# A local-attention and gated feed-forward layer: scores formed once in fp32 and turned, instead of twice, on a four-step schedule

**Profile.** One profiled execution on the slowest core, in us unless ns is written; L12 is line 12 of the kernel. 1 busy time (PEld: TensorE's weight loads), 2 busy tenths in 40 slices (PEclk: granted clock), 3 DMA queues, 4 the chain that ended last, 5 costly groups with the idle time before them and its releaser, 6 DMA issues. The chain is left out here.

```text
span 2732.6 us, 46204 instructions
## 1 busy us (share of the span) xinstructions
PE 2448.5 (90%) x15788; PEld 1242.6 (45%) x15788; DVE 2109.5 (77%) x3000; ACT 1440.6 (53%) x2053; POOL 797.6 (29%) x572
## 2 busy tenths in 40 slices
PE   4799889988999879999999999978889999998887
PEld 2555555555555532222222222235555555555554
DVE  3777777777878559998999899457777777778784
ACT  2455445544454443776767677745445544454543
POOL 3333333333323252121212121033333333324230
PEclk8999999999999987999999999989999999999998
DMA  5111111111111034121212111011111111111111
GB/s 125 39 42 29 37 29 41 29 38 29 36 31 33 11 106 67 29 50 28 51 29 49 29 49 26 1 33 36 37 29 41 29 37 29 41 30 32 32 31 31
DMA packets 155648, 104.61 MB, mean 38 GB/s; under 512 B 104230, under 2 KB 131152, under 8 KB 153232
## 3 DMA queue, kind: packets, MB, share of 16 engines
q1 hardware_dynamic: 120976, 72.52, 11.6%
q0 software_dynamic: 32656, 29.30, 4.9%
q10 hardware_dynamic: 1904, 1.31, 0.2%
HBM read 34.87 MB, written 8.65 MB: 16 GB/s over the span
## 5 line engine op out<-in xcount | busy, mean ns | idle before, releaser
L1474 DVE TENSOR_REDUCE att_neg_half<-psum 128x1 f32<-128x512 f32 x1024 | 654.8, 684 | 29.4 <-PE psum L1375 26.8
L1449 ACT ACTIVATE att_probs<-psum 128x1024 f32<-128x1024 f32 x512 | 496.8, 1023 | 241.4 <-PE psum L1398 239.6
L981 POOL TENSOR_TENSOR f_rot<-f_rot 128x1024 f32<-128x1024 f32 x128 | 301.0, 2352 | 1022.7 <-DVE f_rot L836 1022.7
L986 POOL TENSOR_TENSOR f_diag<-f_neg_max,ident 128x1024 bf16<-128x1024 f32 x128 | 300.8, 2361 | 128.8 <-DVE f_neg_max L865 128.8
L717 ACT ACTIVATE f_log_ss<-f_ssc 128x16 f32<-128x16 f32 x128 | 27.9, 218 | 572.8 <-DVE f_ssc L845 572.8
L573 PEld LDWEIGHTS psum<-f_q_pad,f_k_blk 128*128 128x128 f32 x2048 | 268.9, 191 | 36.9
L1398 PE MATMUL psum<-Q,K 96*128 96x512 bf16 x1024 | 270.7, 386 | 11.4 <-issue 10.7
L525 PE MATMUL psum<-wqkv,f_hT 128*128 128x512 f32 (+1 forms) x512 | 250.7, 613 | 26.6 <-DMA f_hT<-xs 17.8
L1409 PE MATMUL psum<-att_probs,att_vq 128*9 128x512 f32 x2048 | 271.4, 602 | 0.6 <-ACT att_probs L1449 0.6
L573 PE MATMUL psum<-f_q_pad,f_k_blk 128*128 128x128 f32 x2048 | 269.9, 275 | 0.0
L857 DVE CAST f_q_rnd<-f_q_pad 128x1024 bf16<-128x1024 f32 x128 | 88.5, 691 | 192.3 <-ACT f_q_pad L731 192.3
(11 more groups left out here) (159 smaller groups left out, 4061.7 us busy)
## 6 DMA issues: line engine op xcount, KB each, us to landing
f_v_mix<-f_v_cur SPq DMA_DIRECT2D x256, 130.0 KB, 2.2
f_k_blk<-f_k_blk SPq DMA_DIRECT2D x128, 128.0 KB, 2.3
Q<-qk_parts POOLq DMA_DIRECT2D x16, 576.0 KB, 2.3
K<-qk_parts POOLq DMA_DIRECT2D x48, 192.0 KB, 9.1
f_hT<-xs SPq DMA_DIRECT2D x64, 128.0 KB, 2.5
qk_parts<-prj_parts SPq DMA_DIRECT2D x16, 256.0 KB, 4.7
Qm<-qk_parts POOLq DMA_DIRECT2D x40, 64.0 KB, 2.2
Km<-qk_parts POOLq DMA_DIRECT2D x80, 32.0 KB, 2.4
```

Source lines behind the costliest of these rows:

```text
L981: nc.gpsimd.tensor_tensor(rot[b][:, :], rot[b][:, :], rot2[b % 2][:, :], ALU.add).then_inc(add_done, 1)
L986: nc.gpsimd.tensor_tensor(diag[b % 2][:, :, :, :], neg_max[:, b, :].rearrange("p (j w) -> p w j", w=2).unsqueeze(3).broadcast_to([P, 2, PA ...
L1449: nc.scalar.activation(probs[u % 2][:, 2 * e:2 * e + 2, :], e_slot(e), ACT.Exp, scale=float(DH) ** -0.5).then_inc(e_done, 1)
L1474: last = nc.vector.tensor_reduce(neg_half[:, q.slot(ahead), row, kc:kc + 1], bank[:, :], AX.X, ALU.max, negate=True)
```

**Old kernel.**

| quantity | value |
|---|---|
| median time, three runs | 2729.31 us |
| the profiled execution: its own time, its span | 2734.27 us, 2732.6 us |
| busy share PE (TensorE), DVE (VectorE), ACT (ScalarE), POOL (GpSimd) | 90%, 77%, 53%, 29% |
| 60 to 500 us (first FFN phase): PE busy, DVE, ACT, POOL | 392.06, 337.39, 211.58, 157.33 us of 440 |
| 1000 to 1900 us (binarised attention): PE, DVE | 842.49, 775.27 us of 900 |
| 2000 to 2690 us (second FFN phase): PE, DVE, ACT, POOL | 625.23, 522.31, 335.24, 229.97 us of 690 |
| 350 to 950 us: feed-forward tiles, by the 44 evictions of attention outputs (4 a turn) | 11 turns in 600 us |
| mean of one, per batch: rotate L831, and L836 twice | 1217 ns, 677 ns each |
| sums of squares L841, scaling by the norms L851 (both DVE) | 1208, 1380 ns |
| roundings L857, L860 (DVE) | 691, 552 ns |
| addition in the rotation L981, diagonal L986 (both POOL) | 2352, 2361 ns |
| exponential of 1024, L750; squares of 1024, L703 (ACT) | 1017, 1023 ns |
| projection of q and k for one batch, L525 (PE), at 616.07 us | 1.88 us |
| divide: L871 and L874 (DVE); turned outputs of two batches, L596 (PE), at 612.47 us | 202 and 691 ns; 1.89 us |
| one record of the outputs L588 (PE) at 606.64 us; at 610.70 us, just after a wait of 2.85 us | 0.22 us; 0.32 us |

**Reference program.**

```python
def _layer(x, wqkv, qs, ksc, wo, lg, lb, w1, b1, w2, b2):   # 8 heads of 64, window 64
    h = shift_token(x)
    q, k, v = split(h @ wqkv)                 # 128 -> 3 x 512, to heads
    q, k = l2norm(q) * qs, l2norm(k) * ksc
    q, k = rotary_xpos(q, k)
    sim = q_window @ (window before, window)  # scores of 64 queries and 128 keys, * 8
    sim = where(mask, -max, sim)
    o = softmax(sim) @ v_windows
    x = x + o @ wo
    h = layernorm(shift_token(x)) * lg + lb
    a, g = split(h @ w1 + b1)
    return x + (a * gelu(g)) @ w2 + b2
x = x + 0.5 * ffn(layernorm(x)); x = x + attention(layernorm(x)); x = x + 0.5 * ffn(layernorm(x))
```

**Change tried.** It touches the FFN phases and the masks that they use. The scores are formed once, in fp32, with the queries on the partitions: two mask products and sixteen products of a 64 x 64 block of queries with 128 keys, in place of eight bf16 and eight fp32 products of 128 x 128. VectorE takes the maximum and subtracts it, ScalarE takes one exponential of 1024 columns in place, TensorE turns the probabilities in eight transposes, and ScalarE copies them out of PSUM for the products with the values. GpSimd scales q and k by their norms and clips the sums of squares, which VectorE did; the roundings on VectorE and the diagonals on GpSimd go. The turn is cut in four steps. Step 0 of tile n projects batch 3, turns q and k and forms scores of batch 1, and turns the probabilities and finishes the outputs of batch 0; each later step does the same one batch further on, with parts of the feed-forward tile between. On VectorE a step is: rotate, sums, maximum and subtraction, divide (with the additions and gates of f between).

```diff
+        qkT = [sb(f"qkT{b}", [P, 2, PAIRS, 3 * WIN]) for b in range(B)]
+        neg_max = sb("neg_max", [P, B, FH])
+        probsT = [sb(f"probsT{i}", [P, FH, P]) for i in range(2)]
...
-        neg_max = sb("neg_max", [P, B, PAIRS * 2])
-        diag = [sb(f"diag{i}", [P, 2, PAIRS, P], BF16) for i in range(2)]
...
             def scores(n, b):
...
-                for i in range(2):
-                    nc.tensor.matmul(pair(b)[:, i, :].rearrange("p (j n) -> p j n", j=2), m.ident_b[:, :],
-                                     m.mask_q[:, bass.ds(n.later, 1), :].broadcast_to([P, 2, 2 * P]),
+                pe.wait_ge(qk_evicted, n.cur(b))
+                for h2 in range(2):
+                    nc.tensor.matmul(pair(b)[:, h2, :].rearrange("p (j n) -> p j n", j=PAIRS), m.ident_b[:, :],
+                                     m.mask[:, bass.ds(n.later, 1), :].broadcast_to([P, PAIRS, P]),
                                      start=True, stop=False, skip_group_check=True)
                 for j in range(PAIRS):
-                    for w in range(2):
-                        o_ = (j % 2 * 2 + w) * P
-                        last = nc.tensor.matmul(
-                            pair(b)[:, j // 2, o_:o_ + P], q_rnd[b % 2][:, j, w, :, :].rearrange("p h i -> p (h i)"),
-                            k_rnd[b % 2][:, j, w:w + 2, :].rearrange("p a j -> p (a j)"),
-                            start=False, stop=True, skip_group_check=True)
+                    for h2 in range(2):
+                        for w in range(2):
+                            half = slice(FD * h2, FD * h2 + FD)
+                            last = nc.tensor.matmul(
+                                pair(b)[WIN * w:WIN * (w + 1), h2, j * P:(j + 1) * P],
+                                qkT[b][half, 0, j, WIN * (w + 1):WIN * (w + 2)],
+                                qkT[b][half, 1, j, WIN * w:WIN * (w + 2)],
+                                start=False, stop=True, skip_group_check=True)
                 last.then_inc(s_ready, 1)
...
-            def scores_turned(n, b):
-                pe.wait_ge(d_ready, n.cur(b))
-                for w in range(2):
-                    mask = m.mask_k[:, bass.ds(n.later, 1), :] if w == 0 else m.mask_k[:, 1:2, :]
-                    nc.tensor.matmul(pair(b)[:, w, :].rearrange("p (h i) -> p h i", h=FH), m.ident_b[:, :],
-                                     mask.broadcast_to([P, FH, WIN]),
-                                     start=True, stop=False, skip_group_check=True)
-                    nc.tensor.matmul(pair(b)[:, w, :], m.ones_b[:, :], diag[b % 2][:, w, :, :].rearrange("p j i -> p (j i)"),
-                                     start=False, stop=False, skip_group_check=True)
-                    for j in range(PAIRS):
-                        last = nc.tensor.matmul(
-                            pair(b)[:, w, j * P:(j + 1) * P], k_blk[b][:, j, w:w + 2, :].rearrange("p a j -> p (a j)"),
-                            q_pad[b][:, j, w, :, :].rearrange("p h i -> p (h i)"),
-                            start=False, stop=True, skip_group_check=True)
-                last.then_inc(st_ready, 1)
+            def turn_probs(n, b):
+                pe.wait_ge(p_ready, n.cur(b))
+                for h in range(FH):
+                    last = nc.tensor.transpose(pair(b)[:, h // 4, (h % 4) * P:(h % 4 + 1) * P],
+                                               rot[b][:, h * P:(h + 1) * P], m.ident[:, :])
+                last.then_inc(pt_ready, 1)
...
-                pe.wait_ge(p_ready, n.cur(b))
+                pe.wait_ge(pt_evicted, n.cur(b))
                 pe.wait_ge(v_evicted, n.cur(b))
...
                 for h in range(FH):
                     for w in range(2):
                         last = nc.tensor.matmul(
                             pair(b)[WIN * w:WIN * (w + 1), h // 4, (h % 4) * (FD + 1):(h % 4 + 1) * (FD + 1)],
-                            probs[:, w, h, :], (v_cur if w else v_mix)[b][:, h, :], start=True, stop=True)
+                            probsT[b % 2][:, h, WIN * w:WIN * (w + 1)], (v_cur if w else v_mix)[b][:, h, :],
+                            start=True, stop=True)
                 last.then_inc(pv_ready, 1)
...
             def turn(n, f, x):
                 if n:
-                    turn_qk(n, 0)
+                    project_qk(n, 3)
                     turn_qk(n, 1)
-                    project(n, 2)
+                    turn_probs(n, 0)
                 if f:
-                    project_out(f)
-                if n:
-                    scores(n, 0)
+                    project_out(f, 0)
+                if n:
                     scores(n, 1)
+                    outputs(n, 0)
+                    project_v(n, 3)
+                if f:
+                    project_out(f, 1)
+                if n:
+                    turn_outputs(n, 0)
+                if x:
+                    project_qk(x, 0)
+                if n:
+                    turn_qk(n, 2)
                 if f:
                     centre(f)
                 if n:
-                    project(n, 3)
-                    scores_turned(n, 0)
+                    turn_probs(n, 1)
+                    scores(n, 2)
                 if f:
                     variance(f, n)
                 if n:
-                    scores_turned(n, 1)
-                    outputs(n, 0)
+                    outputs(n, 1)
+                if x:
+                    if f:
+                        pe.wait_ge(lv_ready, f.now())
+                    project_v(x, 0)
+                if n:
+                    turn_outputs(n, 1)
                 if f:
+                    if x:
+                        pe.wait_ge(v_evicted, x.cur(0))
                     gated(f, 0, n is None)
-                if n:
-                    outputs(n, 1)
-                    turn_outputs(n, 0)
+                if x:
+                    project_qk(x, 1)
+                if n:
+                    turn_qk(n, 3)
+                    turn_probs(n, 2)
+                    scores(n, 3)
                 if f:
                     gated(f, 1, n is None)
                 if n:
-                    turn_outputs(n, 1)
-                    turn_qk(n, 2)
-                    turn_qk(n, 3)
+                    outputs(n, 2)
                 if f:
                     gated(f, 2, n is None)
-                if x:
-                    project(x, 0, f)
-                if n:
-                    scores(n, 2)
-                    scores(n, 3)
+                if n:
+                    turn_outputs(n, 2)
+                if x:
+                    project_qk(x, 2)
+                    if f:
+                        pe.wait_ge(u_ready, f.chunk(CH - 1))
+                    project_v(x, 1)
+                    turn_qk(x, 0)
                 if f:
                     project_down(f, n is None)
-                if x:
-                    project(x, 1)
-                if n:
-                    scores_turned(n, 2)
-                    scores_turned(n, 3)
-                    outputs(n, 2)
+                if n:
+                    turn_probs(n, 3)
+                if x:
+                    scores(x, 0)
+                if n:
                     outputs(n, 3)
-                    turn_outputs(n, 2)
+                if x:
+                    project_v(x, 2)
+                if n:
                     turn_outputs(n, 3)
...
             def evict_qk(n, b):
                 if isinstance(n.it, int):
-                    act.wait_ge(zeroed, 2)
+                    act.wait_ge(zeroed, 1)
                 act.wait_ge(tr_ready, n.cur(b))
-                act.wait_ge(st_ready, n.prev(b))
+                act.wait_ge(s_ready, n.prev(b))
                 act.wait_ge(kprev_done[b], n.copied())
-                nc.scalar.activation(k_blk[b][:, :, 1:3, :], pair(b)[:, 1, :].rearrange("p (j w i) -> p j w i", j=PAIRS, w=2), ACT.Copy)
-                qt = pair(b)[:, 0, :].rearrange("p (j w i) -> p j w i", j=PAIRS, w=2)
-                nc.scalar.activation(q_pad[b][0:64, :, :, 0, :], qt[0:64], ACT.Copy)
-                nc.scalar.activation(q_pad[b][64:128, :, :, 1, :], qt[64:128], ACT.Copy).then_inc(qk_evicted, 1)
+                nc.scalar.activation(qkT[b][:, :, :, WIN:3 * WIN], pair(b).rearrange("p q (j i) -> p q j i", j=PAIRS),
+                                     ACT.Copy).then_inc(qk_evicted, 1)
+            def exponentials(n, b):
+                act.wait_ge(shift_ready, n.cur(b))
+                nc.scalar.activation(rot[b][:, :], rot[b][:, :], ACT.Exp).then_inc(p_ready, 1)
+            def evict_probs(n, b):
+                act.wait_ge(pt_ready, n.cur(b))
+                act.wait_ge(pv_ready, n.cur(b) - 2)
+                nc.scalar.activation(probsT[b % 2][:, :, :].rearrange("p h t -> p (h t)"),
+                                     pair(b).rearrange("p a n -> p (a n)"), ACT.Copy).then_inc(pt_evicted, 1)
...
             def sums(n, b):
+                dve.wait_ge(ssc_ready, n.prev(b))
```

(235 more changed lines are left out.)

62 lines of the change are left out of this document (22 added, 40 removed).

**Forecast.** TensorE was taken to bound the FFN phases; the new step chain gives 52.9 us a turn. A 1.6 us gain over 33 turns is 53 us, about 30 after a slower TensorE: 2700 us, range 2610 to 2800.

**After the run.** About level: a run takes 0.25% more time than it did.

The changed kernel takes 2739.49 us (median; 2736.74 to 2747.16), the kernel before 2732.91 us in the same runs (2728.47 to 2738.8): 1.0025 times as long, 95% interval 1.0013 to 1.0036. The change made the kernel slower by a quarter of a per cent.

The account below looks back on a forecast made before the run.

Parts of the forecast that it names:

- TensorE's scores work would shrink: FFN phases, TensorE: smaller scores work and added transposes together save 0.3 to 1.2 us a batch, 1.2 to 4.8 a turn.
- the two waits before: TensorE's waits for the exponential and the staged residual, 3.8 us a turn, find other work between them and should go.
- The sum of the steps: Each FFN turn: a new chain of about 11.5 us a step, lengthened to 11.7, 12.9, 13.3 and 15.0, totals 52.9 us.
- a slower TensorE behind the waits: At each step's end TensorE runs slower after waits, losing part of the 53 us gain and leaving about 30 us.
- the chain as the prediction lists it: Within each step: projection 1.75 us, squares 1.0, rotate 2.6, sums 1.2, maximum 1.2, subtraction alike, divide 0.9, turned outputs 0.6.
- 33 equal turns: Both FFN phases have some 33 turns; a gain of 1.6 us over them is 53 us, about 30 after losses.
- The strongest way to a slower end: Quadrant products do not overlap (3.5 us a batch); with slower TensorE a turn takes 56.5 us, about 2795 us; slower overall 0.40.

**Why the prediction was wrong.**

The forecast was 2700 us, faster than before; measured were 2739.49 us against 2732.91, 1.0025 times as long (1.0013 to 1.0036). The range, 2610 to 2800 us, holds the time; the direction is wrong.

**The main cause.** The change takes 4.4 us of scores work a turn from TensorE, and the turn does not follow TensorE's work any more: it follows the chain squares, rotate, sums, maximum, subtraction, divide on ScalarE and VectorE, at whose end TensorE waits before it turns the outputs (52.0 us in eleven turns). The worst place is step 3, the last of the turn's four, where ScalarE runs the exponential, the copy of the values and the eviction of q and k ahead of the squares that start the chain; in layer 2 TensorE stands 4.11 us there. With the squares moved ahead of those three, and no work removed, the kernel took 2631 us in place of 2739; with VectorE's subtraction left out it took 2625 us; and with 3.66 us of useless transposes a turn put into TensorE's wait it was not slower but faster, 2698 us. This last gain, 42 us, is what TensorE's lower clock behind the wait costs: without that loss the change would have been 1.4% faster than the kernel before, not 0.25% slower.

**That TensorE's scores work would shrink** by 1.2 to 4.8 us a turn was right, near the upper end: 4.4 us. The sixteen quarter-size products take 1.03 us (620.78 to 621.81) where eight full ones took about 1.78 (two times 0.89, from 629.74 to 630.63 us in the trace before). The Trainium skill, "TensorEngine Tiling (Array Packing)", section Key Properties, says that different tiles can load weights and multiply in parallel; the trace agrees, since sixteen products of 128 columns each take less time than eight.

**That the two waits before would go** was right: of TensorE's waits for the exponential and for the staged residual, 42.0 us in eleven turns, about 1 us is left. It was of no use, since three others took 87 us: for the divided outputs, for the gate and for the input of the next tile.

**The sum of the steps is where the prediction failed.** It cut the turn into four steps, each from one projection of q and k to the next, gave them 11.7, 12.9, 13.3 and 15.0 us (steps 0 to 3), together 52.9, and allowed some 0.7 us a turn more (23 us in all) for a slower TensorE behind the waits: 53.6 us. A turn of layer 2 has 13.86, 12.72, 12.70 and 15.68 us, together 54.95; one of layer 1 about 14.6, 13.0, 12.7 and 14.4, together 54.7. That a chain through ScalarE and VectorE sets the later steps was right, and the lengths of steps 1 and 2 were right to within 0.6 us. Step 3 is 0.7 us longer in layer 2, half of a microsecond of it in the turned outputs themselves, which the lower clock already slows (0.90 us from start to start, not 0.44), and 0.6 us shorter in layer 1. The squares start 3.3 us late there, and the chain as the prediction lists it has no term for that; how it came to 15.0 us is not said.

Step 0 was put 2.2 us too short for the turn of layer 2 and 2.9 us too short for layer 1. There TensorE does not wait for the divided outputs at all; two other terms make the step long. One was not in the sum: the buffer of the input, hT, is single, so the next tile is staged only after the last projection of the values, and the projection of batch 0 waits 1.56 us for that copy. The other was mis-sized: the lower clock behind the wait of 4.11 us was put at 0.7 us a turn and costs 1.4, as the kernel with the wait filled by idle transposes shows (53.55 us a turn in place of 54.95); 1.2 us of this lies in the projection that opens step 0. The two terms do not simply add up: with the values projected earlier the staging wait went, but the lower clock lasted longer and the turn stayed at 54.6 us. With the squares moved ahead as well, the earlier projection was worth 27 us (2631 to 2605 us).

**The ends of the phase were not in the sum.** A gain was taken for 33 equal turns: 30 us net, about 15 a phase. In the first phase the fourteen full turns gain 7.4 us (0.5 us longer each than before in layer 1, 1.7 us shorter in layer 2), and the two ends lose 7.8, so that the phase is 0.4 us longer. Up to the first output projection it takes 12.9 us more (80.2 us against 67.4; 1.6 us of this lies behind the first product of that turn, where TensorE ran at its lower clock), and at its end 5.1 us less. The start seems to be long because the steps of the first two turns run their whole chain with little feed-forward work to put into the waits. It fits that this stretch took 73.4 us, not 80.2, with VectorE's subtraction left out; no run isolates the rest.

**The strongest way to a slower end was not what happened.** It rested on quarter-size products that do not overlap, 3.5 us a batch; sixteen of them took 1.03 us, so they do. The slower clock that it added was real.

What stays open is part of the last 6.6 us between the two medians. In the profiled executions the two FFN phases together are 1.4 us longer and the untouched attention between them 2.9 us (837.0 and 839.9 us); that stretch takes 835.4 to 840.4 us in the traces of five other kernels that share it, so these 2.9 us need no cause in the change.

**What to carry to other kernels.**

When work is taken from the busiest engine, add up the chain that each step of the new order must run through, engine by engine and in each engine's own program order, with the buffers that have only one copy; the longest step is where to look, and the operation that opens its chain should stand as early as it can in its engine's order. Here one line of order on ScalarE was worth 108 us of 2739, nearly as much as the subtraction that the change had added to VectorE (114 us), the clock's part counted in both. A wait on TensorE also costs what the products behind it lose to the lower clock (42 us here). What is saved behind the wait can be lost in the same way: with the wait for the input of the next tile taken away, and nothing else changed, the turn stayed as long as it was.

**What the runs showed of the hardware.**

In the changed kernel, behind TensorE's wait of 4.11 us before the turned outputs, the granted clock was 0.51 from 628 to 629 us and 0.59 from 629 to 632 us, the lower of the two levels (1.2 GHz) for most of it, and 1.00 from 632 to 634 us. With 32 idle transposes in the wait it was 1.00 throughout (614 to 622 us of that run). The Trainium skill, "TensorE: Matmul & The Clock Gate", section What's actually happening, says that the throttled clock is the default and activity releases it; the trace agrees. The length of the wait does not settle it alone: with the squares moved ahead the clock held behind 1.82 us (1.00 from 650.8 to 653.8 us), and with the values projected earlier as well it fell behind 1.83 us (0.57 from 637 to 640 us). GpSimd's product with a broadcast factor took 1.90 us (L969) where its sum of two full tensors took 2.36 us (L957), both 128 x 1024 in fp32.
